# Low parts of the expert weights beside the first own attention, and weight products in row pairs

## The chip, the cores and the metric

One Trainium2 chip, all 8 of its cores, one program that is the same on each. The metric is the device time of the slowest core in microseconds. TensorE is called PE here, VectorE DVE, ScalarE ACT, GpSimd POOL and SyncE SP.

## The reference

Two decoder layers on x (16 batches, 128 tokens, 128 features), each step with a residual and a layer norm. What the change touches is the first attention (16 heads, causal, head size 64), the step ahead of the second layer, and the second layer's first attention and its experts:

```python
q = jnp.einsum('ntc,hdc->nhtd', x_q, w_q)
k = jnp.einsum('ntc,hdc->nhtd', x_q, w_k)
v = jnp.einsum('ntc,hdc->nhtd', x_q, w_v)
a = jnp.einsum('nhtd,nhsd->nhts', q, k) / math.sqrt(q.shape[3])
a = jax.nn.softmax(jnp.where(causal_forbidden[None, None], -jnp.inf, a), axis=3)
y = jnp.einsum('nhts,nhsd->nthd', a, v).reshape(a.shape[0], t, -1)
return y @ w_o
...
x = _layernorm(x + _L0_attn_ref(x, L0_attn_w_q, L0_attn_w_k, L0_attn_w_v, L0_attn_w_o), axis=-1)
x = _layernorm(x + _L0_xattn_ref(x, ctx_1024), axis=-1)
x = _layernorm(x + _L0_ffn_ref(x, ...), axis=-1)
x = _layernorm(x + _L1_attn_ref(x, L1_attn_Wq, L1_attn_Wk, L1_attn_Wv, L1_attn_Wo), axis=-1)
x = _layernorm(x + _L1_xattn_ref(x, ctx_1024, ctx_1024, mask_Bx1xSxS2_if1, ...), axis=-1)
x = _layernorm(x + _L1_ffn_ref(x, ...), axis=-1)
```

`_L0_xattn_ref` is a recurrence over 128 positions that updates a weight matrix at each one; `_L0_ffn_ref` keeps the 32 largest of 128 softmax scores of a token, once for the inputs and once for the outputs of a matrix product; `_L1_attn_ref` is causal with a window of 16 back; `_L1_ffn_ref` has 8 experts of width 408, the best 2 for each token.

## The kernel before

Three stages run one after the other. **The first attention** (`wide_attention`) and **the recurrence** handle all 16 batches on every core. **The own stage** (`own_batches`) handles the core's own 2 batches: the gated ffn, the layer's norm, the first own attention (i = 0), the second own attention on the context (i = 1) and the experts.

The first attention uses no q, k or v. For each head it makes M = Wk'Wq (in `m_products`, line 272) and N = Wv'Wo (line 317), each a product over the head size of 64 into a 128x128 result. Four heads are a group, one bank of PSUM. Scores are then (X M) X', and outputs come from N. M, N and all that follows are split into a high part, rounded to fp32r by ACT (XH line 369, MH 374, ZH 380, NH 414, PTH 420, OH 426), and a low part, the rest, by DVE (XL 433, ML 438, ZL 444, NL 505, PTL 511, OL 523). `products3` (lines 144 to 146) adds high times high, high times low and low times high. Each engine's order is written out by hand in a loop over k: at step k PE makes the scores of slot k, then z (X M) of slot k+5, at k = 1 to 4 the weight products, then the transposes of slot k-3, the outputs of slot k-4 and the products with N of slot k-8. Before the loop come `keep_clock` (13 products of a constant tile, line 139, whose result is never read), then M of groups 0 and 1 and z of slots 0 to 4. M of groups 2 and 3 goes to the banks `tp`, N to the banks `op`. PE waits for `qk_landed` ahead of the first M and for `vo_landed` ahead of the first N. DVE's row minimum and copy of the scores into `a_E` is line 492; ACT takes the exponential, POOL scales the result by 1/sum (line 241).

The four weights come as 64 partitions of 8 KB: Wq and Wk in partitions 0 to 63 of the tiles RES and CTXT, Wv and Wo in partitions 64 to 127. ACT's queue issues Wk (line 364); SP's queue issues Wq, the first 256 KB of X transposed (XT), Wo, Wv, the causal mask and so on (lines 205 to 211).

In the own stage the expert weights GP and UP (3328 columns each) are cut into 14 `pieces` of 512 or 256 columns. For each, ACT's `weights_high` (line 1404) writes the high part, and POOL's `weights_low` (line 1176) then the low part. ACT does the first 7 after the softmax's exponentials of the gated ffn, and the rest after it has copied `xgt` (line 1410). The experts' products wait for all 14 low parts (line 1333). DVE meanwhile takes the 32 best (`keep_best`: 4 rounds of MAX8 and MATCH_REPLACE8 for each of 2 batches, then `sel` line 1572), `nrs` (line 1577, 128x4), `xg` (line 1581), `keep_best` again, t1 and t2 (lines 1587, 1590), RES (line 1594) and the norm: statistics, variance (line 1605), a wait for POOL's power (line 1149), X (line 1490). PE transposes xg (line 1249), makes y (lines 1255, 1256), runs `keep_clock` with 10 products, transposes X (line 1265), and makes q, k, v and the scores (line 1289). ACT writes QU (line 1427, four of them, semaphore `qu`). DVE writes KX (line 1617) and then, for 8 units, the window's copy of the scores with the row minimum (line 1643), reciprocals (1632) and outputs (1634).

Of the kernel before, what the change touches and what calls it, by code (L numbers as in the profile page):

```python
# [16 lines left out]
B, S, D = 16, 128, 128  # L17
CORES = 8
OWN = B // CORES
P = 128  # L20
H = 16
DH0 = 64
DH1 = D // H
HU = 4
NU = H // HU
# [28 lines left out]
def need(eng, sem, value):  # L54

    if value <= 0:
        return
    eng.wait_ge(sem, value)


def decoder_program(nc, a, out):
    with ExitStack() as ctx:
# [21 lines left out]
        RES = sb("RES", [P, B, D])  # L84
        CTXT = sb("CTXT", [P, B, S])
# [69 lines left out]
        def wide_attention(nmask, later_loads):  # L155
            GROUPS = H // HU
# [6 lines left out]
            MFIRST = 2  # L163
# [13 lines left out]
            with ExitStack() as scope:  # L177
# [13 lines left out]
                PTH, PTL = lsb("PTH", [P, 2, HU, S], FR), lsb("PTL", [P, 2, HU, S], FR)  # L191
                least, total, rl = lsb("least", [P, 2, HU]), lsb("total", [P, 3, HU]), lsb("rl", [P, 2, HU])

                WQ0, WK0 = RES[0:DH0], CTXT[0:DH0]
                WV0, WO0 = RES[DH0:2 * DH0], CTXT[DH0:2 * DH0]
                sp, tp, op = [[bank(f"{w}{i}") for i in range(2)] for w in ("sp", "tp", "op")]
                zp, yp = bank("zp"), bank("yp")

                mp, np_ = sp + tp, op + op
# [66 lines left out]
                def _(pe):  # L266
                    pe.wait_ge(still_ready, 1)
                    keep_clock(yp[:], 13)

                    def m_products(g):  # L270
                        for h in range(HU * g, HU * g + HU):
                            ins = nc.tensor.matmul(mp[g][:, h % HU, :], WK0[:, h, :], WQ0[:, h, :], start=True, stop=True)
                        ins.then_inc(m_ready, 1)

                    pe.wait_ge(qk_landed, 16 * 2)
                    for g in range(MFIRST):
                        m_products(g)

                    pe.wait_ge(xh_ready, 1)
                    pe.wait_ge(xl_ready, 1)  # L280
# [15 lines left out]
                    for k in range(SLOTS + LY):  # L296
                        if k < SLOTS:
                            n, part, q = k, k // 4 % 2, quad_of(k)
# [6 lines left out]
                                      (ZH[:, part, :, n % 4, :], ZL[:, part, :, n % 4, :])).then_inc(s_ready, 1)  # L305
                        if k + LZ < SLOTS:
                            z(k + LZ)
                        g = k - 1
                        if 0 <= g < GROUPS - MFIRST:
                            m_products(g + MFIRST)  # L310
                        if 0 <= g < GROUPS:

                            if g == 0:
                                pe.wait_ge(vo_landed, 16 * 2)
                            need(pe, nl_ready, g - 1)
                            for h in range(HU * g, HU * g + HU):
                                ins = nc.tensor.matmul(np_[g][:, h % HU, :], WV0[:, h, :], WO0[:, h, :], start=True, stop=True)
                            ins.then_inc(n_ready, 1)
                        if LT <= k < SLOTS + LT:
                            n = k - LT  # L320

# [17 lines left out]
                        if LO <= k < SLOTS + LO:  # L339
                            n = k - LO  # L340
# [726 lines left out]
        def own_batches(GP, UP, YT, out):  # L1067
# [17 lines left out]
            with ExitStack() as scope:  # L1085
# [45 lines left out]
                early = len(pieces) // 2  # L1131
# [14 lines left out]
                def _(pool):  # L1146
# [24 lines left out]
                    def weights_low(first, last):  # L1171
                        for i in range(first, last):
                            w, h, l, part = pieces[i]

                            pool.wait_ge(m["wh"], i + 1)
                            nc.gpsimd.tensor_tensor(l[:, part], w[:, part], h[:, part].bitcast(F32), ALU.subtract).then_inc(m["wl"], 1)

                    weights_low(0, early + 1)
                    for l in norms[:3]:
                        pool.wait_ge(l["var"], 1)  # L1180
                        power(l, TOK)
                        if l is norms[0]:
                            weights_low(early + 1, len(pieces))

                    pool.wait_ge(m["hh"], NCH - RING)
                    pool.wait_ge(norms[2]["rstd"], 1)
# [580 lines left out]
def host_layout(inputs):  # L1767
    n = {k: np.asarray(v) for k, v in inputs.items()}
    c = np.ascontiguousarray
    r = np.arange  # L1770
    t, s = r(S)[:, None], r(S)[None, :]
    g = {
        "wq0": c(n["L0_attn_w_q"].transpose(1, 0, 2)),
        "wk0": c(n["L0_attn_w_k"].transpose(1, 0, 2)),
        "wv0": c(n["L0_attn_w_v"].transpose(1, 0, 2)),
        "wo0": c(n["L0_attn_w_o"].reshape(H, DH0, D).transpose(1, 0, 2)),
        "ident": np.eye(P, dtype=np.float32),
        "ident16": np.eye(P, dtype=np.float32).astype(mybir.dt.np(BF16)),
        "causal": np.where(s > t, -NEG, 0.0).astype(np.float32),
# [60 lines left out]
```

## Time and profile before

| what | us |
|---|---|
| three runs | 545.83, 544.52, 545.88 |
| median | 545.83 |
| profiled execution, its own time | 543.78 |
| its span on the slowest core (core 1) | 542.0 |
| first attention: start of the first and the last instruction that writes `a_E` | 19.4 and 219.2 |
| own stage: from ACT's XT to the variance after the first own attention | 441.29 to 467.85 |
| PE busy in the span | 455.6 (84%) |
| DVE, ACT, POOL busy | 399.4, 384.5, 170.3 |

A row of the timeline has its start in us from the span's start, its duration (of the whole run of instructions, where the count at the end is over 1), the engine, the line, the operation, what it writes and reads, the count, and in brackets how long the engine had been idle and what ended that. Times in one row of the windows are busy time within the window. 1.76 us of the profiled execution lie outside the span of its slowest core.

### The profile page before, as it was taken

How to read it: one execution, taken by the hardware profiler on the slowest of the kernel's cores; microseconds unless marked ns; L12 is line 12 of the kernel's file. 1: busy time of each engine (PE TensorE's matmuls, PEld its weight loads, DVE VectorE, ACT ScalarE, POOL GpSimd, SP SyncE). 2: the span in 40 equal slices, each digit the busy share in tenths (PEclk: the TensorE clock that was granted, in tenths of full speed). 3: DMA queues.
4: the chain of work that ended last, by engine and by line, in shares of the span. 5: the costliest groups of instructions: out<-in, count | busy, mean ns of one | idle time of the engine just before them, and what ended most of it. 6: DMA issues, size and time to landing. Idle time of an engine off the chain costs nothing. (4 is left out here: it accounts for less than half of the span.)

```text
span 542.0 us, 10271 instructions; the slowest of 8 cores (537.4 to 542.0 us)
## 1 busy us (share of the span) xinstructions
PE 455.6 (84%) x2459; PEld 351.6 (65%) x2459; DVE 399.4 (74%) x1950; ACT 384.5 (71%) x1392; POOL 170.3 (31%) x260
## 2 busy tenths in 40 slices
PE   7999999999999999875448877778678189798995
PEld 4777888888888888655236655566464047475994
DVE  1799888989898989654477878778676966353765
ACT  2799999999999999741466767666645539392762
POOL 0245334443443323341244333433323750000000
PEclk8999999999999999997657766677579569897898
DMA  8780000000000000061303144133000000000000
GB/s 185 206 236 1 1 1 2 1 2 0 2 0 2 1 1 1 1 202 59 118 11 82 49 87 88 50 81 87 1 2 1 0 0 2 0 2 1 0 1 11
DMA packets 9124, 21.43 MB, mean 40 GB/s; under 512 B 2508, under 2 KB 5384, under 8 KB 8296
## 3 DMA queue, kind: packets, MB, share of 16 engines
q1 hardware_dynamic: 8984, 20.25, 14.1%
q10 hardware_dynamic: 80, 0.52, 0.4%
q8 instruction: 20, 0.33, 0.3%
q14 instruction: 40, 0.33, 0.2%
HBM read 19.79 MB, written 0.19 MB: 37 GB/s over the span
## 5 line engine op out<-in xcount | busy, mean ns | idle before, releaser
L241 POOL TENSOR_TENSOR a_P<-a_P,a_rl 128x512 f32<-128x512 f32 x64 | 66.6, 1040 | 122.3 <-DVE a_rl L485 122.3
L394 ACT ACTIVATE a_P<-a_E,a_least 128x128 f32<-128x128 f32 x256 | 99.9, 395 | 0.0
L492 DVE CUSTOM_DVE_ANT_0 a_E<-a_sp,causal 128x128 f32<-128x128 f32 x256 | 58.0, 283 | 0.5 <-PE a_sp L146 0.5
L940 ACT ACTIVATE rec_YC<-rec_PN 128x32 f32<-128x32 f32 x128 | 29.8, 233 | 35.2 <-DVE rec_PN L1013 17.5
L444 DVE TENSOR_TENSOR a_ZL<-a_zp,a_ZH 128x512 fp32r<-128x512 f32 x57 | 39.4, 692 | 17.3 <-ACT a_ZH L380 15.5
L394 ACT ACTIVATION_READ_ACCUMULATOR a_P<-a_E,a_least 128x1 f32 x256 | 48.9, 191 | 0.0
L779 POOL TENSOR_TENSOR rec_gt<-rec_GW,rec_YC 128x80 f32<-128x80 f32 (+2 forms) x90 | 31.5, 350 | 52.2 <-ACT rec_YC L940 50.3
L511 DVE TENSOR_TENSOR a_PTL<-a_tp,a_PTH 128x512 fp32r<-128x512 f32 x64 | 43.6, 681 | 3.2 <-ACT a_PTH L420 3.0
L523 DVE TENSOR_TENSOR a_OL<-a_op,a_OH 128x512 fp32r<-128x512 f32 x64 | 43.6, 681 | 1.0 <-ACT a_OH L426 1.0
L426 ACT CAST a_OH<-a_op 128x512 fp32r<-128x512 f32 x64 | 37.8, 590 | 6.0 <-PE a_op L146 3.1
L329 PE MATMUL a_tp<-ident,a_P 128*128 128x128 f32 x256 | 38.5, 272 | 0.7 <-POOL a_P L241 0.7
L420 ACT CAST a_PTH<-a_tp 128x512 fp32r<-128x512 f32 x64 | 37.8, 590 | 0.3 <-PE a_tp L329 0.3
L329 PEld LDWEIGHTS a_tp<-ident,a_P 128*128 128x128 f32 x256 | 31.7, 141 | 9.2 <-POOL a_P L241 1.5
L1005 DVE SCALAR_TENSOR_TENSOR rec_CF<-rec_sq,rec_CF 128x16 f32<-128x16 f32 (+7 forms) x128 | 31.3, 244 | 7.2 <-ACT rec_sq L945 7.0
L380 ACT CAST a_ZH<-a_zp 128x512 fp32r<-128x512 f32 x57 | 33.4, 586 | 1.1 <-PE a_zp L146 1.0
L1013 DVE TENSOR_TENSOR_SCAN rec_PN<-rec_YC,rec_W 128x64 f32<-128x64 f32 x112 | 31.4, 280 | 3.7 <-ACT rec_YC L940 1.8
L945 ACT ACTIVATE rec_sq<-rec_YC 128x16 f32<-128x16 f32 x128 | 29.4, 230 | 4.2
L144 PE MATMUL a_op<-a_PTH,a_XSH 128*128 128x512 f32 x64 | 30.8, 481 | 0.3 <-DVE a_PTL L511 0.2
L1149 POOL TENSOR_TENSOR rstd<-rstd,half 128x4 f32<-128x4 f32 (+1 forms) x8 | 7.1, 889 | 74.8 <-DVE rstd L1605 64.0
L139 PEld LDWEIGHTS rec_np<-still 128*128 128x128 bf16 x288 | 23.2, 121 | 8.9 <-DVE rec_W L1055 5.8
L761 POOL TENSOR_TENSOR rec_gm<-rec_graw,rec_same 128x384 f32<-128x384 f32 (+1 forms) x15 | 13.0, 868 | 43.7 <-ACT rec_graw L915 43.7
L139 PE MATMUL rec_np<-still 128*128 128x128 bf16 x288 | 24.9, 261 | 2.1 <-DVE rec_W L1036 1.0
(335 smaller groups left out, 1357.7 us busy)
## 6 DMA issues: line engine op xcount, KB each, us to landing
rec_GW<-gstore SPq DMA_DIRECT2D x15, 512.0 KB, 5.6
DWT<-in_dwT SPq DMA_DIRECT2D x1, 1664.0 KB, 9.0
GP<-in_gpT SPq DMA_DIRECT2D x1, 1664.0 KB, 9.2
UP<-in_upT SPq DMA_DIRECT2D x1, 1664.0 KB, 13.3
CTXT<-in_ctxT SPq DMA_DIRECT2D x1, 1024.0 KB, 8.5
XT<-in_xT SPq DMA_DIRECT2D x1, 768.0 KB, 10.8
rec_UT<-rec_uTk SPq DMA_DIRECT2D x12, 64.0 KB
CTXT<-in_wk ACTq DMA_DIRECT2D x1, 512.0 KB, 5.3
```

The lines of the kernel that those rows point to most:

```text
L139: nc.tensor.matmul(bank_ap, still[:, 0:P], still[:, 0:columns], start=True, stop=True)
L241: nc.gpsimd.tensor_tensor(Pb[:, n % 3], Pb[:, n % 3], rl[:, n % 2, :].unsqueeze(2).to_broadcast([P, HU, S]), ALU.mult).then_inc(pn_ready, 1)
L329: ins = nc.tensor.transpose(tp[n % 2][:, h, :], Pb[:, n % 3, h, :], ident[:])
L380: nc.scalar.copy(ZH[:, m // 4 % 2, m % 4], z_bank(m)[:]).then_inc(zh_ready, 1)
L394: ins = nc.scalar.activation(Pb[:, n % 3, h, :], Eb[:, n % 2, h, :], ACT.Exp, scale=-1.0, bias=least[:, n % 2, h:h + 1], accum_out=total[: ...
L420: nc.scalar.copy(PTH[:, n % 2], tp[n % 2][:]).then_inc(pth_ready, 1)
L426: nc.scalar.copy(OH[:, n // 4 % 2, :, n % 4, :], op[n % 2][:]).then_inc(oh_ready, 1)
L444: nc.vector.tensor_tensor(ZL[:, m // 4 % 2, m % 4], z_bank(m)[:], ZH[:, m // 4 % 2, m % 4].bitcast(F32), ALU.subtract).then_inc(zl_ready, 1)
L492: ins = nc.vector.tensor_tensor_reduce(Eb[:, n % 2, h, :], sp[n % 2][:, h, :], nmask[:], 1.0, MOST, ALU.add, ALU.min, accum_out=least[:, n ...
L511: nc.vector.tensor_tensor(PTL[:, n % 2], tp[n % 2][:], PTH[:, n % 2].bitcast(F32), ALU.subtract).then_inc(ptl_ready, 1)
L523: nc.vector.tensor_tensor(OL[:, n // 4 % 2, :, n % 4, :], op[n % 2][:], OH[:, n // 4 % 2, :, n % 4, :].bitcast(F32), ALU.subtract).then_in ...
L779: nc.gpsimd.tensor_tensor(gt[:, s % 2, at:n], pairs[:, at:n], fresh(j, s).unsqueeze(1).to_broadcast([P, n - at, B]), ALU.mult).then_inc(gt ...
```

## The change

First, the four weights of the first attention lie on the host as 128 partitions of 4 KB: groups 0 and 2 of the heads are in partitions 0 to 63, groups 1 and 3 in 64 to 127, and `head(w, h)` gives the block of a head. Wq and Wv share the tile RES (first and second half of its free dimension), Wk and Wo share CTXT. Second, the products of two groups alternate head by head, so that neighbours in PE's order lie in different halves of the rows and write different banks. M of groups 2 and 3 are both made at k = 1 (before: k = 1 and 2), N of groups 0 and 1 at k = 1 (before 1 and 2), N of groups 2 and 3 at k = 3 (before 3 and 4). Third, POOL makes no low part of the expert weights before the power of the norm ahead of the first own attention; after it, POOL waits for all four `qu` of that attention and then makes all 14. ACT, DVE and SP keep their order.

```diff
-                WQ0, WK0 = RES[0:DH0], CTXT[0:DH0]
-                WV0, WO0 = RES[DH0:2 * DH0], CTXT[DH0:2 * DH0]
+                WQ0, WK0 = RES[:, 0:H // 2], CTXT[:, 0:H // 2]
+                WV0, WO0 = RES[:, H // 2:H], CTXT[:, H // 2:H]
+
+                def head(w, h):
+                    g = h // HU
+                    return w[DH0 * (g % 2):DH0 * (g % 2) + DH0, HU * (g // 2) + h % HU, :]
...
-                    def m_products(g):
-                        for h in range(HU * g, HU * g + HU):
-                            ins = nc.tensor.matmul(mp[g][:, h % HU, :], WK0[:, h, :], WQ0[:, h, :], start=True, stop=True)
-                        ins.then_inc(m_ready, 1)
+                    def m_product(h):
+                        return nc.tensor.matmul(mp[h // HU][:, h % HU, :], head(WK0, h), head(WQ0, h), start=True, stop=True)
 
                     pe.wait_ge(qk_landed, 16 * 2)
-                    for g in range(MFIRST):
-                        m_products(g)
+                    for h in range(HU):
+                        for g in range(2):
+                            ins = m_product(HU * g + h)
+                            if h == HU - 1:
+                                ins.then_inc(m_ready, 1)
...
-                        g = k - 1
-                        if 0 <= g < GROUPS - MFIRST:
-                            m_products(g + MFIRST)
-                        if 0 <= g < GROUPS:
-
-                            if g == 0:
+                        if k == 1:
+                            for h in range(HU):
+                                for g in range(MFIRST, GROUPS):
+                                    ins = m_product(HU * g + h)
+                                    if h == HU - 1:
+                                        ins.then_inc(m_ready, 1)
+                        if k in (1, 3):
+                            if k == 1:
                                 pe.wait_ge(vo_landed, 16 * 2)
-                            need(pe, nl_ready, g - 1)
-                            for h in range(HU * g, HU * g + HU):
-                                ins = nc.tensor.matmul(np_[g][:, h % HU, :], WV0[:, h, :], WO0[:, h, :], start=True, stop=True)
-                            ins.then_inc(n_ready, 1)
+                            need(pe, nl_ready, k - 1)
+                            for h in range(HU):
+                                for g in (k - 1, k):
+                                    of = HU * g + h
+                                    ins = nc.tensor.matmul(np_[g][:, h, :], head(WV0, of), head(WO0, of), start=True, stop=True)
+                                    if h == HU - 1:
+                                        ins.then_inc(n_ready, 1)
...
-                    weights_low(0, early + 1)
                     for l in norms[:3]:
                         pool.wait_ge(l["var"], 1)
                         power(l, TOK)
                         if l is norms[0]:
-                            weights_low(early + 1, len(pieces))
+
+                            pool.wait_ge(attn[0]["qu"], NU)
+                            weights_low(0, len(pieces))
...
+    halves = lambda w: c(w.reshape(2, 2, HU, DH0, D).transpose(1, 3, 0, 2, 4).reshape(P, H // 2, D))
     g = {
-        "wq0": c(n["L0_attn_w_q"].transpose(1, 0, 2)),
-        "wk0": c(n["L0_attn_w_k"].transpose(1, 0, 2)),
-        "wv0": c(n["L0_attn_w_v"].transpose(1, 0, 2)),
-        "wo0": c(n["L0_attn_w_o"].reshape(H, DH0, D).transpose(1, 0, 2)),
+        "wq0": halves(n["L0_attn_w_q"]),
+        "wk0": halves(n["L0_attn_w_k"]),
+        "wv0": halves(n["L0_attn_w_v"]),
+        "wo0": halves(n["L0_attn_w_o"].reshape(H, DH0, D)),
```

PE's order before, from the end of step k = 1 to the transposes of k = 3 (`a_tp` and `a_op` are the banks of M and N there; `a_sp` scores, `a_zp` and `a_yp` z; x4 are the four heads of a group):

```order
L272 MATMUL a_tp<-RES,CTXT 128x128 x4
L317 MATMUL a_op<-CTXT,RES 128x128 x4
L144 MATMUL a_sp<-a_ZH,a_XH 128x512
L145 MATMUL a_sp<-a_ZL,a_XH 128x512
L146 MATMUL a_sp<-a_ZH,a_XL 128x512
L144 MATMUL a_yp<-a_XH,a_MH 128x512
L145 MATMUL a_yp<-a_XL,a_MH 128x512
L146 MATMUL a_yp<-a_XH,a_ML 128x512
L272 MATMUL a_tp<-RES,CTXT 128x128 x4
L317 MATMUL a_op<-CTXT,RES 128x128 x4
L144 MATMUL a_sp<-a_ZH,a_XH 128x512
```

The same place in the changed kernel (its lines 275 and 326 are 272 and 317 before):

```order
L275 MATMUL a_tp<-RES,CTXT 128x128 x8
L326 MATMUL a_op<-CTXT,RES 128x128 x8
L144 MATMUL a_sp<-a_ZH,a_XH 128x512
L145 MATMUL a_sp<-a_ZL,a_XH 128x512
L146 MATMUL a_sp<-a_ZH,a_XL 128x512
L144 MATMUL a_yp<-a_XH,a_MH 128x512
L145 MATMUL a_yp<-a_XL,a_MH 128x512
L146 MATMUL a_yp<-a_XH,a_ML 128x512
L144 MATMUL a_sp<-a_ZH,a_XH 128x512
```

All of M's second half and half of N now stand in one piece of 16 products after the scores of slot 1, and the four of each that stood after the scores of slot 2 are gone from there.

POOL's order before in the own stage, from the second attention's V (`own_VA`) to the power of the second norm (`rstd` 128x2; the rows between are the low parts):

```order
L1168 TENSOR_TENSOR own_VA<-own_V2S,bv 128x32x8
L1176 TENSOR_TENSOR own_GPL<-GP,own_GPH 128x512 x6
L1176 TENSOR_TENSOR own_GPL<-GP,own_GPH 128x256
L1176 TENSOR_TENSOR own_UPL<-UP,own_UPH 128x512
L1149 TENSOR_TENSOR rstd<-rstd,half 128x2
L1176 TENSOR_TENSOR own_UPL<-UP,own_UPH 128x512 x5
L1176 TENSOR_TENSOR own_UPL<-UP,own_UPH 128x256
```

And in the changed kernel (lines 1178, 1186 and 1159 are 1168, 1176 and 1149 before):

```order
L1178 TENSOR_TENSOR own_VA<-own_V2S,bv 128x32x8
L1159 TENSOR_TENSOR rstd<-rstd,half 128x2
L1186 TENSOR_TENSOR own_GPL<-GP,own_GPH 128x512 x6
L1186 TENSOR_TENSOR own_GPL<-GP,own_GPH 128x256
L1186 TENSOR_TENSOR own_UPL<-UP,own_UPH 128x512 x6
L1186 TENSOR_TENSOR own_UPL<-UP,own_UPH 128x256
```

The eight low parts that stood ahead of the first norm's power now stand behind it, with the six others, and all 14 are ahead of the second norm's power.

## Rows read from the trace of the kernel before

**Rows 1.** The cores: span and mean granted clock of TensorE

```profile
core 1: 542.0 us, clock 0.861
```

**Rows 2.** The timeline, 0 to 16 us, of PE and ACT

```profile
1.20 5.25 PE L139 MATMUL a_yp<-still 128*128 128x512 bf16 x13 [1.20 <-DVE still L430]
...
8.74 3.37 PE L272 MATMUL a_sp<-RES,CTXT 64*128 64x128 f32 x16 [2.30 <-DMA RES<-in_wq]
9.52 0.62 ACT L369 CAST a_XH<-XT 128x512 fp32r<-128x512 f32 x1 [6.68 <-DMA XT<-in_xT]
...
10.44 0.60 ACT L374 ACTIVATE a_MH<-a_sp 128x512 fp32r<-128x512 f32 x1 [0.30 <-PE a_sp L272]
...
12.04 0.79 PE L144 MATMUL a_zp<-a_XH,a_MH 128*128 128x512 f32 x1
```

**Rows 3.** DMA issues, 0 to 40 us: KB, us to landing

```profile
RES<-in_wq SPq DMA_DIRECT2D x1, 512.0 KB, 8.0
```

**Rows 4.** The windows: PE, PEld, DVE, ACT, POOL; PEclk; DMA share; GB/s

```profile
4.00:7.00 3.00, 2.44 (x7) 0.70 (x5) 0.00 (x0) 0.00 (x0) 0.00 (x0) 1.00 0.97 197
8.50:13.50 5.00, 4.76 (x20) 4.25 (x21) 2.08 (x3) 1.81 (x3) 0.00 (x0) 0.57 1.02 199
14.20:16.00 1.80, 1.80 (x5) 1.36 (x5) 1.07 (x2) 0.70 (x2) 0.00 (x0) 0.50 0.97 388
...
36.00:38.00 2.00, 2.00 (x12) 1.66 (x11) 2.00 (x7) 2.00 (x9) 0.00 (x0) 1.00 0.95 348
```

**Rows 5.** The timeline of PE, steps 1 and 3

```profile
21.27 0.82 PE L272 MATMUL a_tp<-RES,CTXT 64*128 64x128 f32 x5
...
22.91 0.50 PE L144 MATMUL a_sp<-a_ZH,a_XH 128*128 128x512 f32 x1
...
27.72 1.16 PE L317 MATMUL a_op<-CTXT,RES 64*128 64x128 f32 x8
28.80 0.66 PE L329 MATMUL a_tp<-ident,a_P 128*128 128x128 f32 x4
```

**Rows 6.** The windows, 20 to 40 us, in the columns of rows 4

```profile
20.00:40.00 20.00, 20.00 (x119) 15.92 (x118) 17.71 (x76) 19.75 (x70) 8.60 (x9) 1.00 0.73 202
```

**Rows 7.** The timeline of DVE, 424.5 to 447 us

```profile
425.47 1.64 DVE L1572 SCALAR_TENSOR_TENSOR own_sel<-own_wk,own_ex 128x128 f32<-128x128 f32 x2
427.03 1.22 DVE L1577 TENSOR_SCALAR own_nrs<-own_rs 128x4 f32<-128x4 f32 x1
428.29 2.58 DVE L1581 SCALAR_TENSOR_TENSOR own_xg<-own_sel,own_nrs,X 128x128 f32<-128x128 f32 x2
...
434.42 0.48 DVE L1572 SCALAR_TENSOR_TENSOR own_sel<-own_wk,own_ex 128x128 f32<-128x128 f32 x2
...
437.38 0.17 DVE L1605 TENSOR_SCALAR rstd<-moments 128x2 f32<-128x2 f32 x1
438.37 2.50 DVE L1490 TENSOR_SCALAR X<-RES,moments,rstd 128x128 f32<-128x128 f32 x2 [0.82 <-POOL rstd L1149]
```

**Rows 8.** The timeline of POOL, 415 to 472 us

```profile
423.19 8.27 POOL L1176 TENSOR_TENSOR own_GPL<-GP,own_GPH 128x512 fp32r<-128x512 f32 x7 [1.70 <-ACT own_GPH L1404]
...
438.31 6.85 POOL L1176 TENSOR_TENSOR own_UPL<-UP,own_UPH 128x512 fp32r<-128x512 f32 x6
468.10 0.69 POOL L1149 TENSOR_TENSOR rstd<-rstd,half 128x2 f32<-128x2 f32 x1 [22.94 <-DVE rstd L1605]
```

**Rows 9.** The timeline of PE, 430 to 450 us

```profile
430.92 0.69 PE L1249 MATMUL own_bank<-ident,own_xg 128*128 128x128 f32 x2 [10.59 <-DVE own_xg L1581]
...
434.97 4.45 PE L139 MATMUL own_bank<-still 128*128 128x512 bf16 x10
```

**Rows 10.** The timeline of DVE, 468 to 471 us: the next normalising

```profile
468.83 0.60 DVE L1490 TENSOR_SCALAR X<-RES,moments,rstd 128x128 f32<-128x128 f32 x2 [0.81 <-POOL rstd L1149]
```

**Rows 11.** The timeline of ACT, 421 to 447 us

```profile
442.46 1.57 ACT L1427 ACTIVATE own_QU<-own_bank,umask 128x256 f32<-128x256 f32 x4 [0.79 <-PE own_bank L1274]
```

**Rows 12.** The tile a_E: ns of one, min/median/max

```profile
L492 DVE CUSTOM_DVE_ANT_0 a_E<-a_sp,causal x256: 257/285/294, 19.4 to 219.2; 128x128 f32<-128x128 f32 x128
```

## The prediction

> **What bounds the kernel now.** I read the cores first [rows 1]: core 1, whose trace the rows come from, is the slowest of the eight. Then the timeline of the first 16 us, since the change alters the first loads. PE runs its constant products to 6.45 us, waits 2.30 us for Wq and makes M at 8.74; ACT waits for XT until 9.52; the first z starts at 12.04 [rows 2]. Wq lands 8.0 us after its issue [rows 3]. While the loads go to 64 partitions the core's DMA moves 197 GB/s at a busy share of 0.97; later loads, to 128 partitions, move 388 and 348 GB/s at the same share [rows 4]. So the start is bound by the loads into half of the partitions, not by TensorE. In the attention proper PE is busy 20.00 of 20 us and ACT 19.75 [rows 6]: both are full, so work taken from PE alone is worth little there.
>
> The own stage is one chain of short steps, which the timeline of DVE shows. From 425.47 to 440.87 DVE's steps follow each other, and PE waits 10.59 us for xg [rows 9]. The reader is to compare the same instruction at two times. `sel` x2 takes 1.64 us at 425.47, while POOL makes low parts (423.19 to 431.46), and 0.48 at 434.42, when POOL is idle. `nrs` on 128x4 takes 1.22, a like instruction on 128x2 takes 0.17 at 437.38. X takes 2.50 at 438.37, beside POOL's second batch that began at 438.31, and 0.60 at 468.83, without one [rows 7, 8, 10]. One of POOL's pieces lasts about 1.2 us (8.27 / 7): each held DVE instruction lasts as long as one piece.
>
> **The start.** Removed: loads into half the partitions. The bytes are the same. Wk, Wq and the first XT are 1.31 MB; at 197 GB/s they need 6.7 us, and at 388 3.4. The first two must land for M, and Wq's 8.0 us less the 5.3 that 1.05 MB take at 197 leaves 2.7 us of issue and latency; with 3.4 us for all three, Wq lands about 6.1 us after its issue at 0.74 or sooner: at 6.5 at most, just as PE's constant products end. M starts at about 6.5, 2.2 us earlier. At 348 GB/s it would be 0.4 later.
>
> The Trainium skill, page "SBUF — State Buffer", section "Door 1: The DMA port swizzle", has 64 partitions served by half the ports, 196 GB/s at 1 MiB, and 328 GB/s for 128. The first agrees with the 197 of the trace; at 328 the three loads would need an estimated 4.0 us instead of 3.4, and M would start 0.6 us later.
>
> M's 16 records took 3.37 us, at the half clock level for the most part [rows 2, 4]. In pairs and at the full level they should take about 1.1: the piece of 16 records at k = 1, 8 of M in rows 0 to 63 and 8 of N in rows 64 to 127, took 1.64 us (21.27 to 22.91), while 8 records of N alone took 1.08 (27.72 to the transposes at 28.80) [rows 5]; so some did run side by side. (Each product of the order stands as two records.) With 8.74 + 3.37 = 12.11 and z at 12.04, z now waits for M's end. After: 6.5 + 1.1, then MH 0.60 [rows 2] and ML about 0.7, z at 8.9 to 9.0: **-3.1**. Bounds: -2.0, if the clock stays at its half level longer than before, relative to the work; -5.1, if it never falls. (The mean level was 0.57 in 8.5 to 13.5 and 0.50 in 14.2 to 16 [rows 4]; the z products from 12.04 to 16 would need half of their 4 us at the full level, up to 2 us less.) I take -3.1, since the same long stretch of constant products comes before.
>
> **The weight products.** Before: 1.64 us at k = 1 and the same at k = 2, 1.08 at k = 3 and the same at k = 4 [rows 5], 5.44 in all. After: 32 records in pairs at k = 1, some 2.0, and 16 at k = 3, 1.0. PE saves 2.4 us. But ACT had only 0.25 us to spare in 20 us [rows 6], and its order is unchanged; also NH of group 0 now comes 0.3 us later. Bounds: +0.3 and -2.4 (all of PE's time counts). I take **-0.3**, the end nearest to ACT's spare time.
>
> **The low parts.** Two batches of POOL leave the chain. `sel` 1.64 to 0.48, -1.16; `nrs` 1.22 to 0.17, -1.05; `xg` x2 2.58 to about 0.53 (between `sel` 0.48, the same form, and X 0.60), -2.05; X 2.50 to 0.60, -1.90. Together -6.2, of which -4.3 stand ahead of xg. With xg 4.3 earlier PE starts its 10 constant products at 430.7 instead of 434.97 and ends them at 435.1 [rows 9]; X is done at 434.7. They were hidden before (X done at 440.87, they ended at 439.42) and now end last: 0.4 to 0.65 us are lost. Sum **-5.6**. ACT is free when xg comes: its order there is the same and it had waited.
>
> Added: POOL's wait for all four `qu`, then 14 pieces: 7 took 8.27 us and 6 took 6.85 [rows 8], with one more at 1.2 it is 16.3. Queued behind them is the power of the second norm, wanted at 468.10 - 5.6 = 462.5 [rows 8]. The last QU ended at 444.03 [rows 11] and will near 438.4, so the pieces end at 454.7, with 7.8 us to spare. The experts that need them come later. POOL sat idle for 22.94 us there [rows 8], so its time is free. What DVE does beside them reads PSUM in each instruction (lines 1643, 1632, 1634): of the nearest kind, the copy of scores into a_E, 256 took 257 to 294 ns [rows 12] although POOL was busy 8.60 of 20 us beside them [rows 6]. I price the meeting at nothing; ends 0 and +14 (below).
>
> **Sum.** -3.1 - 0.3 - 5.6 = -9.0. The profiled execution took 543.78, so 534.8; the median of the runs shown is 2.05 higher, and on it the forecast is **536.8 us**.
>
> **Rivals.** (1) *POOL holds DVE in the attention.* If the pieces hold what DVE does between 438.4 and 454.7 as they held `nrs` (about 1.0 us each beyond its own time), up to 14 instructions are held, +14 us; some of that falls into DVE's waits, so +10 to +14. Net +1 to +5, about 548.5: slower. It decides from 11 of 14 pieces on, as 10.6 us of holding outweigh 9.0 and the 1.6 that can be told. For it: four of four kinds in rows 7 were held. Against: those had all tile operands in SBUF, and the a_E copies were never held. Chance 0.04.
>
> The Trainium skill, page "SBUF — State Buffer", section "Who interferes with whom", lets DVE and GpSimd lock each other out only for certain forms: fast modes between SBUF tiles, and two SBUF operands against a GpSimd instruction that reads SBUF. The trace agrees on both sides so far (1.22 against 0.17, and 294 at most).
>
> (2) *The loads don't get faster*, because eight cores read together at 2 to 6 us and the memory, not the partitions, sets 197 GB/s. Then M starts at 8.7; its pairs, half as long as 3.37, end at 10.5, and z waits for MH and ML until 11.8 instead of 12.04. The sum is -0.2 - 0.3 - 5.6 = -6.1: 539.7. For it: all cores do start at once. Against: 388 GB/s at 14.2 to 16, when the others load as well. Chance 0.12.
>
> (3) *The pairs don't run side by side.* PE takes each product at the pace of the row alone, 0.135 us a record. M's end is then 1.1 us later, PE at k = 1 takes 4.3 us in one piece, and ACT waits: +1.1 and +0.5 on the sum, 538.4. Against: 16 records in 1.64 us. Chance 0.10. The Trainium skill, page "TensorE: Matmul & The Clock Gate", Part 3, has matmuls start and end strictly in order, and weight loads overlap a running product where the row groups differ; both fit a pair that overlaps by its weight load alone, as in this rival.
>
> (4) *The clock stays up at the start*: -5.1 for -3.1, 534.8. Chance 0.12. (5) *The change does part*: X or xg held by something else, half of 5.6 only: 539.6. Chance 0.05.
>
> **How the numbers follow.** The forecast has the rest, 0.57. The half clock level around 422 to 439 may end a step earlier or later against the products of the first own attention: 1.2 us either way. Low: 536.8 - 2.0 (rival 4) - 1.2 - 1.1 (half the way from the median to the profiled execution) = 532.5. High: 539.7 (rival 2) + 1.2 = 540.9, rounded to 541.0. A measurement of this kernel can tell 0.3%, 1.6 us, from no change. Faster by more: 0.93, all but rival 1 and some overlap of misses; same 0.04; slower 0.03.
>
> **What would show it.** Wq landing 6 us or less after its issue, at over 320 GB/s; M at 6.5 to 7 us in under 1.5 us; z at 9; 32 records at k = 1 in about 2 us; `sel` 0.48, `nrs` 0.17, `xg` and X 0.5 to 0.6; the constant products ending 4.4 us after xg's; POOL's 14 pieces from 438 to 455 with line 1643's instructions at 0.29. Wrong it would be if those lengthen to 1.2 us, if POOL's second power comes late, or if the start is no earlier.

## The result and the profile after

| | median us | ratio to before, 95% interval |
|---|---|---|
| before | 545.86 | 1 |
| changed | 539.29 (its profiled execution 538.94) | 0.9878 (0.9852 to 0.9904) |

That is 6.6 us less; 536.8 was forecast, with a range of 532.5 to 541.0. The change was timed a second time, beside the last experiments, with a ratio of 0.9864 (0.9847 to 0.9882). Some executions of any of these kernels fall in a slower state, in which the cores of one die show a lower clock; ratios, here and below, leave them out, while the medians in the table are over all runs. The sign, the range and the larger part (the own stage) hold; the start gave about a third of what was forecast.

The cores of the changed kernel, now led by core 2 (span and mean granted clock):

```profile
core 1: 536.3 us, clock 0.866
core 2: 537.1 us, clock 0.863
...
core 4: 530.8 us, clock 0.874
```

They differ by more than before, so one core can't stand for all: where the start is spoken of, means over the eight cores are given, each worked out from the timeline of every core in the profiled execution.

| mean of 8 cores, us | before | changed |
|---|---|---|
| first M starts | 9.09 | 7.49 |
| XH starts (XT has landed) | 10.22 | 9.35 |
| first z starts | 12.54 | 11.55 |
| first copy of scores into a_E starts ("first scores" below) | 19.81 | 18.94 |
| from there to the end of the attention's last yT | 213.99 | 214.12 |
| reciprocal of the sums (`own_rs`) to first QU | 17.07 | 11.48 |
| first to last of the eight QU, start to start (the last four are the second own attention's) | 29.35 | 29.14 |

**The own stage** first, since it answers the forecast line by line. DVE's timeline of the changed kernel, against [rows 7]:

```profile
427.18 0.47 DVE L1583 SCALAR_TENSOR_TENSOR own_sel<-own_wk,own_ex 128x128 f32<-128x128 f32 x2
427.56 0.17 DVE L1588 TENSOR_SCALAR own_nrs<-own_rs 128x4 f32<-128x4 f32 x1
427.76 0.61 DVE L1592 SCALAR_TENSOR_TENSOR own_xg<-own_sel,own_nrs,X 128x128 f32<-128x128 f32 x2
...
435.88 0.60 DVE L1501 TENSOR_SCALAR X<-RES,moments,rstd 128x128 f32<-128x128 f32 x2 [0.82 <-POOL rstd L1159]
```

`sel` is at 0.47, `nrs` at 0.17, `xg` at 0.61 and X at 0.60, where they took 1.64, 1.22, 2.58 and 2.50. POOL's timeline, against [rows 8], shows why, and what came in place of it:

```profile
435.13 0.71 POOL L1159 TENSOR_TENSOR rstd<-rstd,half 128x2 f32<-128x2 f32 x1 [11.93 <-DVE rstd L1616]
440.22 8.12 POOL L1186 TENSOR_TENSOR own_GPL<-GP,own_GPH 128x512 fp32r<-128x512 f32 x7 [4.38 <-ACT own_QU L1438]
448.29 8.13 POOL L1186 TENSOR_TENSOR own_UPL<-UP,own_UPH 128x512 fp32r<-128x512 f32 x7
463.26 0.70 POOL L1159 TENSOR_TENSOR rstd<-rstd,half 128x2 f32<-128x2 f32 x1 [6.84 <-DVE rstd L1616]
```

The 14 pieces take 16.2 us and end 6.84 us before the power that is queued behind them. What DVE does beside them is not held: the copy with the row minimum in the first own attention keeps its length (the groups of DVE in 441 to 465 us, then the same copy in the kernel before in 446 to 470 us, where POOL makes no pieces; busy us, mean ns of one, idle before):

```profile
L1654 DVE CUSTOM_DVE_ANT_0 YT<-own_bank,window 128x128 f32<-128x128 f32 x32 | 7.3, 287 | 4.0 <-PE own_bank L1300 3.4 <-ACT YT L1451 0.6
L1645 DVE TENSOR_TENSOR own_ON<-own_bank,own_rl 128x32 f32<-128x32 f32 x8 | 1.5, 191 | 0.3
L1643 DVE RECIPROCAL own_rl<-own_bank 128x4 f32<-128x4 f32 x8 | 1.4, 181 | 4.1 <-PE own_bank L1320 4.1
```

```profile
L1643 DVE CUSTOM_DVE_ANT_0 YT<-own_bank,window 128x128 f32<-128x128 f32 x32 | 7.4, 287 | 4.9 <-PE own_bank L1289 4.5 <-ACT YT L1440 0.3
```

PE's timeline, against [rows 9]: the 10 constant products now end at 436.93, after X (436.48), as forecast, and the transposes stand behind them.

```profile
428.43 0.69 PE L1260 MATMUL own_bank<-ident,own_xg 128*128 128x128 f32 x2 [6.39 <-DVE own_xg L1592]
...
432.48 4.45 PE L139 MATMUL own_bank<-still 128*128 128x512 bf16 x10
436.72 0.63 PE L1276 MATMUL own_bank<-ident,X 128*128 128x128 f32 x2
437.81 0.73 PE L1285 MATMUL own_bank<-XT,W 128*128 128x256 f32 x2 [0.46 <-ACT XT L1428]
```

**The start.** The timeline of core 2, against [rows 2]:

```profile
1.20 4.55 PE L139 MATMUL a_yp<-still 128*128 128x512 bf16 x13 [1.20 <-DVE still L440]
...
7.83 2.08 PE L275 MATMUL a_sp<-RES,CTXT 64*128 64x128 f32 x16 [2.08 <-DMA RES<-in_wq]
...
11.62 0.62 ACT L379 CAST a_XH<-XT 128x512 fp32r<-128x512 f32 x1 [8.95 <-DMA XT<-in_xT]
12.14 1.08 ACT L384 ACTIVATE a_MH<-a_sp 128x512 fp32r<-128x512 f32 x2
...
12.88 1.28 DVE L448 SCALAR_TENSOR_TENSOR a_ML<-a_sp,a_MH 128x512 fp32r<-128x512 f32 x2
13.71 0.77 PE L144 MATMUL a_zp<-a_XH,a_MH 128*128 128x512 f32 x1 [3.80 <-DVE a_ML L448]
```

M is done at 9.91 (it takes 2.08 us here and on two other cores, at the half clock level, and 1.16 at the full level on the five others), but ACT waits for XT until 11.62, and MH, ML and z stand behind XH. The first z starts 2.09 us (2.08 once) after XH on seven of the eight cores. And the loads are not at 388 GB/s. The windows of core 2 in the columns of [rows 4], and its DMA issues (KB, us to landing):

```profile
4.00:7.00 3.00, 1.75 (x7) 0.54 (x5) 0.00 (x0) 0.00 (x0) 0.00 (x0) 1.00 1.02 217
7.00:10.00 3.00, 2.08 (x16) 1.79 (x16) 0.00 (x0) 0.00 (x0) 0.00 (x0) 0.64 1.02 151
14.20:16.00 1.80, 1.80 (x6) 1.34 (x5) 0.02 (x1) 0.59 (x1) 0.00 (x0) 0.50 0.99 365
```

```profile
RES<-in_wq SPq DMA_DIRECT2D x1, 512.0 KB, 7.0
...
XT<-in_xT SPq DMA_DIRECT2D x1, 256.0 KB, 10.4
```

Into 128 partitions the core moves 217 GB/s in 4 to 7 us and 151 in 7 to 10, at a busy share of 1.02. 197 was not the limit of the 64 partitions alone. The same engines move 365 at 14.2 to 16. Core 5 has the most of all cores in 4 to 7 us, 265, and 310 in 7 to 10:

```profile
4.00:7.00 3.00, 3.00 (x13) 1.15 (x13) 0.00 (x0) 0.00 (x0) 0.00 (x0) 1.00 1.00 265
7.00:10.00 3.00, 0.77 (x14) 0.58 (x12) 1.38 (x3) 1.60 (x3) 0.00 (x0) 0.95 0.96 310
```

In the mean of the eight cores the rate in 4 to 7 us went only from 207 GB/s before to 230, and in 7 to 10 us from 214 to 275 (181 and 151 on cores 1 and 2, 273 to 337 on the six others).

**The weight products** do run in pairs; PE's timeline and its longest wait in 19 to 34 us, core 2, against [rows 5]:

```profile
23.06 1.16 PE L275 MATMUL a_tp<-RES,CTXT 64*128 64x128 f32 x16
24.06 1.06 PE L326 MATMUL a_op<-CTXT,RES 64*128 64x128 f32 x16
...
29.73 0.49 PE L326 MATMUL a_op<-CTXT,RES 64*128 64x128 f32 x4 [1.66 <-DVE a_NL L515]
```

Sixteen records take 1.16 us, as eight did. But at k = 3 PE waits 1.66 us for DVE's NL of group 1, as DVE's order did not change: what PE saved turned into a wait.

### The profile page after: what moved, and what is told of

It reads as the page before. It is cut to its first block and busy times, and to the rows that moved or that the text cites. A ratio compares the mean times of both kernels' runs of the same rounds, so it can differ in the third digit from the quotient of the medians.

```text
span 537.1 us, 10272 instructions; the slowest of 8 cores (530.8 to 537.1 us)
## 1 busy us (share of the span) xinstructions
PE 450.2 (84%) x2459; PEld 350.0 (65%) x2459; DVE 392.9 (73%) x1950; ACT 384.1 (72%) x1392; POOL 170.4 (32%) x260
## 5 line engine op out<-in xcount | busy, mean ns | idle before, releaser
L139 PEld LDWEIGHTS rec_np<-still 128*128 128x128 bf16 x288 | 27.3, 135 | 7.8 <-DVE rec_W L1065 5.8
L139 PE MATMUL rec_np<-still 128*128 128x128 bf16 x288 | 28.1, 287 | 1.8 <-DVE rec_W L1046 1.0
L144 PE MATMUL a_zp<-a_XH,a_MH 128*128 128x512 f32 x57 | 22.7, 398 | 4.6 <-DVE a_ML L448 3.8
```

Source lines behind the costliest of these rows:

```text
L139: nc.tensor.matmul(bank_ap, still[:, 0:P], still[:, 0:columns], start=True, stop=True)
L144: nc.tensor.matmul(out_ap, lh, rh, start=start, stop=False)
```

## The experiments

**Low parts alone.** On the kernel before:

```diff
-                    weights_low(0, early + 1)
...
-                            weights_low(early + 1, len(pieces))
+                            pool.wait_ge(attn[0]["qu"], NU)
+                            weights_low(0, len(pieces))
```

> The kernel before with POOL's 14 low parts moved behind the first norm's power and the four QU, nothing else. Theory A (the own stage gives all that was forecast, the start little): from the reciprocal of the sums (DVE line 1569) to the first QU 11.5 us instead of 17.1, and 5.6 us less on the whole, ratio 0.990. Theory B (the own stage gives less in time than in the chain, and the start gives the rest): 3.5 us less or fewer, ratio 0.994 or more.

Measured: 0.9897 (0.9882 to 0.9912), 5.6 us less; reciprocal to first QU 11.47 us in the mean of the cores, 17.07 before; first scores at 19.97, close to the 19.81 before. Theory A.

**Weights alone.** The changed kernel with the low parts put back (the diff above reversed).

> The changed kernel with POOL's low parts back where they were; the weights in 128 partitions and the paired products stay. Theory A: the first scores start 0.9 us earlier in the mean of the cores and the order of the products gives nothing, so ratio 0.998 to 1.000. Theory B: the start gives 3 us in most runs and the one profile was an unlucky one, ratio 0.994.

Measured: 0.9992 (0.9964 to 1.0021). First z at 11.22 in the mean, 1.3 earlier than before, first scores at 18.27; reciprocal to QU 17.07. The interval takes in the 0.998 of theory A and leaves out the 0.994 of theory B. It is wide because one of its ten runs took 551.35 us, 4 us more than the next; the ratio of the nine others is 0.998, which is 1.2 us less and fits the 1.5 us that the first scores come earlier. The two parts, 0.9897 and 0.9992, multiply to 0.9889.

**New layout, old order of the products.**

```diff
-                        if k == 1:
-                            for h in range(HU):
-                                for g in range(MFIRST, GROUPS):
-                                    ins = m_product(HU * g + h)
...
+                        if 0 <= g < GROUPS - MFIRST:
+                            m_products(g + MFIRST)
+                        if 0 <= g < GROUPS:
...
+                            for h in range(HU * g, HU * g + HU):
+                                ins = nc.tensor.matmul(np_[g][:, h % HU, :], head(WV0, h), head(WO0, h), start=True, stop=True)
```

> The changed kernel with the weight products in the order of before (group by group, at k = 1 to 4), on the new layout. If pairs and their new places are worth nothing (theory A): the same time as the changed kernel within 0.5 us, and PE's wait of 1.7 us for NL at k = 3 is gone again while its time in products is back at some 5 us. If the pairs matter (theory B): 1 to 1.5 us slower than the changed kernel, with M's 16 records in 2 us or more instead of 1.16 and the first z later by as much.

Measured: 0.9883 (0.9868 to 0.9897), not to be told from the changed kernel. The first M, unpaired, on core 3:

```profile
8.78 1.71 PE L276 MATMUL a_sp<-RES,CTXT 64*128 64x128 f32 x16 [3.28 <-DMA RES<-in_wq]
```

1.71 us against 1.16, which XT's wait swallows. PE's wait for NL at k = 3 is gone, as expected. But from the first scores to the end of the attention it took 214.67 in the mean, where both before and changed take 214.0 to 214.1. On the new layout M of a group and N of the next to it in PE's order lie in the same rows, so the overlap that the kernel before had is gone. PE at k = 1, core 3:

```profile
22.54 1.16 PE L276 MATMUL a_tp<-RES,CTXT 64*128 64x128 f32 x8
23.53 1.05 PE L320 MATMUL a_op<-CTXT,RES 64*128 64x128 f32 x8
```

The 16 records take 2.05 us from the first start to the last end, on the kernel before 1.71, and this comes twice. The new order wins back some 0.6 us that the new layout would have lost; against before it wins nothing. Neither theory as written: the time is that of theory A, but the order is worth something on this layout.

**XT issued first.**

```diff
+                    eng.dma_start(XT[:, 0:4, :], a["xT"][:, 0:4, :]).then_inc(xt0_landed, 16)
                     eng.dma_start(WQ0, a["wq0"]).then_inc(qk_landed, 16)
-                    eng.dma_start(XT[:, 0:4, :], a["xT"][:, 0:4, :]).then_inc(xt0_landed, 16)
```

> The changed kernel with the load of the first 256 KB of XT issued ahead of Wq. Theory A (the start is bound by XT, which now lands last): XT lands by 6 us instead of 8 to 11.6, XH and XL are done before M, Wq lands at 7.5 to 8.5, the first z comes 1 us earlier in the mean of the cores, and the whole is 0.5 to 1 us shorter than the changed kernel. Rival (XT's packets of 2 KB are slow wherever they stand, and hold up what follows): Wq lands at 9 or later, no gain or a loss of up to 1 us.

Measured: 0.9903 (0.9889 to 0.9916), no gain. XH starts at 7.33 in the mean instead of 9.35, but M at 9.15 instead of 7.49, and the first z at 12.57, 1.0 later. What is put first lands first, and the other later: of the three loads the last has landed at 9.15 here and at 9.35 in the changed kernel. That is the rival's outcome, Wq at 9 or later, and it fits a start that is bound by the sum of the bytes, not by their order.

**The rest held back.** SP waits for the first XT:

```diff
+                    eng.wait_ge(xt0_landed, 16)
                     eng.dma_start(WO0, a["wo0"]).then_inc(vo_landed, 16)
```

> The changed kernel in which SP waits for the first XT before it issues Wo, Wv and all that follows. It tells what slows the first 1.31 MB, which in the mean of the cores land 7.4 us after the first packets although the same engines move over 330 GB/s later. If it is this core's own later loads: XT lands by 7.5 us in the mean instead of 9.3, and the first z by 10. If it is what the eight cores take together from memory at that moment: XT lands by 9 as before, within 0.5 us, since the others' later loads are held too and only Wo's share of it is gone, and Wo, Wv and the mask come 2 us later; the whole time the same within 1 us.

Measured: 0.9861 (0.9843 to 0.9878). XH at 7.94 in the mean, 1.4 earlier; first z at 10.05; first scores at 16.41, 2.5 earlier, since the stretch at the half clock level is shorter as well (within the first 40 us 2.6 us in the mean instead of 7.3; on four cores the clock doesn't fall at all). Between the two forecasts, nearer to the first: the later loads of the cores, which start while XT is under way, slow it. Whether it is a core's own Wo or the other seven's isn't told apart, as all hold back. In time it is not to be told from the changed kernel.

**M before X.** ACT makes MH(0) ahead of XH, DVE ML(0) ahead of XL:

```diff
+                    m_high(0)
                     act.wait_ge(xt0_landed, 16)
                     nc.scalar.copy(XH[:, 0], XT[:, 0:4, :]).then_inc(xh_ready, 1)
-                    m_high(0)
                     m_high(1)
```

> The changed kernel with ACT's MH(0) ahead of XH and DVE's ML(0) ahead of XL. In the changed kernel the first z starts 2.09 us after XH starts on seven of eight cores, so XT's landing and the three steps behind it (XH, then MH(0) and ML(0), which stand behind XH and XL) bound it. Expected: z starts 1.3 to 1.4 us after XH starts (0.62 + 0.69) wherever M is ready first, 0.7 us earlier than with the old order, and 0.3 to 0.7 us less on the whole, which a measurement can barely tell. Rival: M's end is late as often as XT, so z gains nothing in the mean of the cores.

Measured: 0.9896 (0.9878 to 0.9914). First z 1.50 us after XH in the mean, 2.20 before the edit: the step is 0.7 us shorter, as expected (the forecast of 1.3 to 1.4 was 0.1 to 0.2 low). XH came at 9.67 on this execution, so z came at 11.17, 0.4 earlier than in the changed kernel, and the whole shows no gain.

**Half of Wq and Wk first.** 256 KB each of groups 0 and 1, then XT, then the rest:

```diff
-                    eng.dma_start(WQ0, a["wq0"]).then_inc(qk_landed, 16)
+                    eng.dma_start(WQ0[:, 0:HU], a["wq0"][:, 0:HU]).then_inc(qk_landed, 16)
...
+                    eng.dma_start(WQ0[:, HU:2 * HU], a["wq0"][:, HU:2 * HU]).then_inc(vo_landed, 16)
```

> The changed kernel with Wq and Wk loaded in halves: groups 0 and 1 (which the first M need) first, 256 KB each, then XT, then the second halves, Wo and Wv; M and N at k = 1 wait for all four. If the start is bound by the bytes ahead of the first z at the shared rate of some 180 to 240 GB/s (theory A): 0.79 MB instead of 1.31 land, M starts at the end of the constant products, 6.5 to 7, XH at 7.5 or earlier and the first z at 9.5 or earlier, 2 us less than the changed kernel at the first scores in the mean, and 1 to 2 us less on the whole. Rival B (small packets of 2 KB cost as much time as the 4 KB ones): XH at 9 as before and no gain.

Measured: M at 6.40 in the mean, at the end of the constant products; XH at 7.94, first z at 10.13, first scores at 16.82, 2.1 earlier than the changed kernel. Theory A in the trace, though XH and z miss its bounds of 7.5 and 9.5 by 0.4 and 0.6. Its four timed runs scattered from 537.09 to 553.77 and give no ratio, so its gain in time stays open.

**Eight constant products for ten.**

```diff
-                        keep_clock(bank[0][:], 10 if l is norms[0] else 6)
+                        keep_clock(bank[0][:], 8 if l is norms[0] else 6)
```

> The changed kernel with 8 instead of 10 constant products ahead of the transposes before the first own attention. In the changed kernel they end 0.4 us after X. Expected if they bound it as forecast: from the reciprocal of the sums to the first QU 11.1 instead of 11.5 us, and the whole 0.4 us less. Rival: with fewer of them the clock comes back to its full level later, q, k, v and the first scores run at the half level, and the stretch from the reciprocal to the second QU is as long or up to 1.2 us longer.

Measured: 0.9935 (0.9917 to 0.9952), 3.5 us less than before and 3 to 4 us worse than the changed kernel (0.9878 and 0.9864): the rival, and more than its 1.2 us. Reciprocal to first QU 11.64 (11.48), first to last QU 30.89 (29.14). Core 1, in the columns of [rows 4]:

```profile
422.30:439.00 16.70, 9.19 (x25) 4.52 (x26) 12.63 (x68) 10.38 (x26) 2.85 (x4) 0.60 0.00 0
439.00:442.00 3.00, 2.98 (x9) 2.35 (x9) 1.19 (x2) 1.90 (x5) 0.39 (x1) 0.50 0.00 0
442.00:446.00 4.00, 3.62 (x10) 1.27 (x10) 2.27 (x20) 1.84 (x8) 4.00 (x4) 0.93 0.00 0
```

The changed kernel, core 2:

```profile
436.00:442.00 6.00, 4.91 (x17) 2.46 (x15) 2.79 (x13) 2.26 (x7) 1.78 (x2) 0.84 0.00 0
442.00:446.00 4.00, 3.82 (x21) 2.49 (x22) 2.64 (x24) 4.00 (x14) 4.00 (x4) 1.00 0.00 0
```

With eight products q, k, v and the first scores run at the half level, 0.50 in 439 to 442. It lasts until 2.4 to 2.6 us after the first QU has started, on every core; with ten it ends 0.6 to 0.9 us ahead of the first QU, on every core. The transposes wait for X here, so the two products' time bought nothing. The chain up to the last QU is 1.9 us longer and the end 0.1 us more; the rest of the 3 to 4 us stays open.

**The rest held back and halves first**, both edits together, with the mask and identities ahead of Wo and Wv:

> The changed kernel with both halves of the idea on the start: only the first halves of Wq and Wk (256 KB each) and the first XT are issued at first; SP waits for XT and then issues the second halves, the mask and identities, Wo and Wv. If the bytes in flight before the first z bound the start: XH at 6.7 or earlier in the mean of the cores (7.94 with either half of the idea alone), the first z at 9 or earlier, the first scores at 15 to 16, 3 us before the changed kernel's, and the whole 1.5 to 2.5 us less than the changed kernel. Rival: the second halves or Wo and Wv now land too late for step k = 1 and PE waits there, no gain over holding the rest alone.

Measured: 0.9854 (0.9827 to 0.9882). XH at 6.28 in the mean, first z at 8.87, first scores at 14.39, 5.4 us before the kernel before. But from there to the end of the attention it takes 216.29 instead of 214.12. Waits on core 7 in 20 to 40 us (us in total, times, longest):

```profile
POOL a_XSH L234 <- DMA X<-in_x: 21.4, 1, 21.4
...
PE a_op L328 <- DVE a_NL L517: 1.7, 1, 1.7
...
ACT a_PTH L432 <- PE a_tp L341: 1.3, 1, 1.3
...
PE a_tp L341 <- POOL a_P L248: 1.2, 1, 1.2
```

and at k = 1 PE waits for Wv:

```profile
16.55 1.16 PE L278 MATMUL a_tp<-RES,CTXT 64*128 64x128 f32 x16 [1.05 <-DMA RES<-in_wv]
```

PE's wait for NL is that of the changed kernel. The others are new. POOL works in order: its XSH waits for X until 22.54 us on this core (19.01 in the changed kernel), the scaling of the first `a_P` stands behind it, and PE's transposes wait 1.2 us for that. Of the 2.2 us that the attention takes longer, 2.0 are lost by the time that the first 16 copies into `a_E` are made. So half of the 4.5 us that the scores gain over the changed kernel is given back to loads that now land too late (Wv, X). Both the expectation (the first scores, 14.39 where 15 to 16 was expected) and its rival (a wait at k = 1, no gain over holding the rest alone) came true. The 1.5 to 2.5 us expected on the whole did not: the changed kernel has 0.9864 in the same comparison, 0.5 us more, which can't be told apart.

**The same with M before X.**

> The same with ACT's MH(0) ahead of XH and DVE's ML(0) ahead of XL. With XT landing at about 6.5 it comes before M is done (7.6), so XH should no longer stand in the way: expected no difference from the kernel without it, or 0.3 us worse where MH(0) now holds XH back.

Measured: 0.9832 (0.9813 to 0.9851). XH at 7.93, first z at 9.45, 0.6 later than without it: where XT lands first, MH(0) holds XH back, by more than the 0.3 us expected at most. It has the lowest ratio of all, but its interval overlaps those of the kernel without the edit and of the changed kernel timed beside it (0.9847 to 0.9882), so it isn't shown to be the better.

**No wait for the four QU.**

```diff
-                            pool.wait_ge(attn[0]["qu"], NU)
                             weights_low(0, len(pieces))
```

> The changed kernel without POOL's wait for the four QU, so that the first low part starts right behind the power. If the wait carries part of the gain: X (128x128, twice) takes 2.5 us again instead of 0.6, KX keeps its 0.69 each since it reads PSUM, and the stretch from the reciprocal of the sums to the first QU is 1.2 to 1.9 us longer (the constant products hide some of it); 1.2 to 1.9 us slower than the changed kernel. Rival: DVE issues X first, so that POOL's piece is held instead and nothing is lost.

Measured: 0.9938 (0.9916 to 0.9960), where the changed kernel timed beside it has 0.9864. DVE's and PE's timelines on its core 5:

```profile
435.92 2.51 DVE L1500 TENSOR_SCALAR X<-RES,moments,rstd 128x128 f32<-128x128 f32 x2 [0.82 <-POOL rstd L1159]
```

```profile
439.42 1.22 PE L1284 MATMUL own_bank<-XT,W 128*128 128x256 f32 x2 [0.46 <-ACT XT L1427]
```

X is back at 2.51 and KX stays at 1.29 for both. Means of the cores: reciprocal to first QU 13.29 (+1.8), first to last QU 30.33 (+1.2), last QU to the end 70.25 (+0.8). That is 3.8 us, and 4.0 in the ratio, more than expected.

The clock tells the parts from each other. On cores 2, 3 and 6 it is back at its full level 2.2 us ahead of the first QU, and the stretch from the reciprocal to the first QU is 12.88 us, 1.4 more than in the changed kernel: this is the hold by itself. On the five others the half level lasts until 4.1 us after the first QU has started (above, 1.22 us for the products that took 0.73 in the changed kernel), and the stretch is 13.54 us, first to last QU 30.5 instead of 30.0. The three cores pay later: a stretch at the half level near the last QU lasts 13.6 us on them and 3.4 on the others, and the way from the last QU to the end takes 71.6 us instead of 69.5. So the hold costs 1.4 us and the clock behind it more than as much again. This is read from the cores of one execution and not tried by itself.

**The changed kernel again.**

> The changed kernel itself, for a ratio taken in the same call as the three others. Expected 6.0 to 6.7 us below the kernel before (ratio 0.988 to 0.989), and again a first z some 1 us earlier than before in the mean of the cores, not 3.

Measured: 0.9864 (0.9847 to 0.9882), 7.4 us less; first z at 11.35 in the mean, first scores at 18.53. The ratio is a little better than expected, the start as expected.

## Why the prediction was partly right

- **The low parts, -5.6.** Right: 17.07 to 11.48 us from the reciprocal to the first QU, -5.6, and the edit alone took 5.6 us off the whole. Each price (0.47, 0.17, 0.60) was right; `xg` came at 0.61 for 0.53. POOL's pieces were free. Rival 1, POOL holding DVE in the attention, did not come: 287 ns for the copy beside POOL and without. The Trainium skill ("SBUF — State Buffer", "Who interferes with whom") has DVE and GpSimd lock each other out where DVE runs in a fast mode between SBUF tiles, and leaves alone a DVE instruction with at most one SBUF input outside these modes. The traces agree on both sides: X takes 2.51 us beside a piece and 0.60 without one, and KX, which reads PSUM, 1.29 us both ways.
- **The constant products.** Right: they end last, and the transposes start 0.24 us after X. That they are worth it was not asked; eight instead of ten cost 3 to 4 us.
- **The start, -3.1.** The step that failed. It measured -1.0 at the first z and -0.9 at the first scores in the mean of the cores (-1.3 and -1.5 in the kernel with the weights' part alone, -1.2 and -1.3 in the repeat). Two things in it were wrong. The rate: "at 388 3.4 us" was taken from 14.2 to 16 us; the first loads get 217 and 151 GB/s on core 2, and 265 and 310 on core 5. M, forecast at 6.5, started at 7.49 in the mean (6.61 at best). The rows were of core 1 alone: on the other cores of the kernel before the rate was 190 to 222 GB/s in 4 to 7 us and 150 to 264 in 7 to 10 us, with most of the bytes in the 8 KB packets of the 64 partitions, so the 197 was no fixed limit of these. I had put at 0.12 the rival that the loads don't get faster; M came 1.6 us earlier, which it excludes, but z only 1.0, and its price, 539.7, is nearer to the 539.29 than the forecast. The Trainium skill ("SBUF — State Buffer", "Door 1: The DMA port swizzle") has 328 GB/s for 128 partitions at 1 MiB, and the estimate from that figure would have been too fast as well: no core reached it in 4 to 7 us. And the bound: I let z wait for M's end, when XT lands 1.9 us after M starts and z stands 2.09 us behind XH. The row that showed it was there: ACT waited for XT until 9.52 [rows 2], and XT's landing was in the sum but not its place in the chain. A slip stands in the working too: 0.74 plus 6.1 us is 6.84 for Wq, not 6.5 at most.
- **The weight products, -0.3.** Near 0 as forecast, if anything on the other side (213.99 and 214.12, +0.1). The pairs do run side by side (1.16 us for 16 records, rival 3 did not come), and PE's saving was worth nothing, but the reason was in part another: the forecast named ACT's spare time, and PE waits 1.66 us for DVE at k = 3. Not foreseen: the new layout without the new order loses 0.6 us, since it ends the overlap of M and N that the prediction had seen in the 1.64 us at k = 1.
- **The clock.** It did not stay up at the start (rival 4): each core had 6.8 us at the half level as before, core 2 10.2.

The measured 539.29 lies in the range, 1.7 us from its slow end, because that end was set by the rival with no gain from the loads. The sum now reads -5.6 - 0.9 + 0.1 = -6.4, against 6.6 measured. It is one of means; the slowest core's start and its way from the attention to the recurrence (from the last yT to the first `rec_YC` 22.7 to 29.1 us over the cores of these kernels, 27.15 and 26.65 in the mean) add a microsecond either way. What stays open: why the first loads are so slow for 5 us. That all the loads of all cores slow each other is supported (XT lands 1.4 us sooner when the rest waits), but memory and the core's own DMA engines were not told apart.

## What to carry to other kernels

- Compare one instruction's length at two times in the trace. If it is several times longer while POOL works from SBUF, price the difference, look where POOL could work beside instructions that read PSUM, and make POOL wait for that stretch: here the changed kernel without the wait is 3.4 us faster than the kernel before, and with it 7.4.
- Take a transfer rate only from a stretch in which the same cores do the same thing. When a load is made faster, ask which load lands next, and follow the chain from that one.
- An engine's saved time in a hand-written order is worth nothing until the engines that feed it are moved as well.

## What the runs showed of the hardware

- Two neighbouring products of 64 rows in different halves and different banks start together: 16 records of M in 1.16 us, 1.71 where the two groups in different halves follow each other, and 2.05 where both lie in one half (core 3 of the kernel before, at 8.24 us), each at the full clock; 8 alone take 1.16 [rows 5].
- Two constant products fewer (0.86 us of PE) kept the clock at 0.50 for q, k, v and the first scores, and cost 3 to 4 us on the whole.
- Eight cores that start with the same loads into 128 partitions, in packets of 4 and 2 KB, get 200 to 265 GB/s each in 4 to 7 us, 151 to 337 in 7 to 10 and 289 to 365 in 14.2 to 16.
